# LayerNorm statistics by bn_stats, and one wide instead of two half-wide subtract and Square, in a linear-attention layer on eight cores

**Profile.** How to read it: one execution, slowest core, us unless ns; L and a number is a source line. 1 busy time by engine, 2 the same in 40 slices (tenths; PEclk the granted TensorE clock), 3 DMA queues, 4 the chain that set the end, 5 groups by cost and what they waited for, 6 DMA issues and landing times.

```text
span 754.0 us, 8562 instructions; the slowest of 8 cores (747.9 to 754.0 us)
## 1 busy us (share of the span) xinstructions
PE 523.3 (69%) x2678; PEld 249.7 (33%) x2678; DVE 303.5 (40%) x643; ACT 230.1 (31%) x441; POOL 89.4 (12%) x76
## 2 busy tenths in 40 slices
PE   0118181999999990666666666999967767777673
PEld 0003131444444440444444451244432332332221
DVE  1350515020022002555555556200027767777674
ACT  1134434376333330333333321933321111111110
POOL 0000000000002000444444430000000000000000
PEclk9999585899999996566665585599977777777776
DMA  8671302000078796000000001410001322313223
GB/s 245 220 248 57 111 28 84 1 1 1 1 227 181 129 178 199 2 1 1 1 1 1 0 12 57 140 57 1 0 1 28 57 45 40 56 29 56 44 41 57
DMA packets 14049, 49.73 MB, mean 66 GB/s; under 512 B 3728, under 2 KB 3729, under 8 KB 13878
## 3 DMA queue, kind: packets, MB, share of 16 engines
q0 software_dynamic: 2448, 16.78, 12.9%
q1 hardware_dynamic: 9254, 24.02, 9.6%
q10 hardware_dynamic: 2304, 8.39, 3.6%
HBM read 40.79 MB, written 16.78 MB: 76 GB/s over the span
## 4 chain that ended last, share of the span: by engine, by line
PE 41%; DVE 23%; issue 10%; ACT 10%; DMA 7%; another core or an unknown queue 7%; DVEq 1%; SPq 1%; ACTq 0%; POOL 0%; POOLq 0%
PE pb L436 16%; PE pb L830 8%; DMA LANDB<-wq 4%; DVE CC L934 2%; PE pb L662 2%; DVE CC L940 2%; DVE CCo L934 2%; DVE SAB L613 2%; PE pb L649 2%; DVE CCo L940 2%; PE pb L817 2%; DVE RBI L929 2%; PE pb L669 2%; PE pb L538 2%
## 5 line engine op out<-in xcount | busy, mean ns | idle before, releaser
L436 PE MATMUL pb<-XNT,WS 128*128 128x512 bf16 x512 | 118.8, 396 | 16.4 <-ACT XNT L495 16.4
L436 PEld LDWEIGHTS pb<-XNT,WS 128*128 128x128 bf16 x512 | 51.4, 101 | 81.5 <-issue 27.4
L649 PE MATMUL pb<-SAB,VO 128*128 128x256 bf16 x128 | 30.7, 359 | 56.5 <-DVE SAB L619 32.9
L489 PE MATMUL pb<-IDB,XNTM 128*128 128x128 bf16 x128 | 13.6, 271 | 73.5 <-DVE XNTM L478 49.1
L402 DVE CAST WS<-LAND 128x1024 bf16<-128x1024 f32 x20 | 16.5, 824 | 117.2 <-DMA LAND<-w 53.6
L830 PE MATMUL pb<-WS,XNT 128*128 128x512 bf16 x256 | 59.9, 389 | 0.0
L685 ACT ACTIVATE VO<-pb 64x256 bf16<-64x256 f32 x64 | 24.2, 378 | 109.0 <-PE pb L669 106.1
L538 PE MATMUL pb<-WS,XNT 128*128 128x512 bf16 x256 | 55.4, 379 | 0.0
L675 POOL TENSOR_TENSOR KVBD<-KVBD,LAMCB 128x512 bf16<-128x512 bf16 x32 | 36.8, 1150 | 138.4 <-DVE KVBD L701 67.0
L954 PE MATMUL pb<-WS,CCo 128*128 128x512 bf16 x128 | 47.6, 548 | 3.6 <-DVE CCo L940 3.4
L954 PE MATMUL pb<-WS,CC 128*128 128x512 bf16 x128 | 46.8, 536 | 3.1 <-DVE CC L940 2.8
(11 more groups left out here) (100 smaller groups left out, 778.8 us busy)
## 6 DMA issues: line engine op xcount, KB each, us to landing
y<-SGT POOLq DMA_DIRECT2D x16, 512.0 KB, 5.0
XV<-x ACTq DMA_DIRECT2D x12, 512.0 KB, 13.3
XTS<-x ACTq DMA_DIRECT2D x4, 512.0 KB, 7.8
LAND<-wq SPq DMA_DIRECT2D x4, 512.0 KB, 5.9
LANDB<-wq SPq DMA_DIRECT2D x4, 512.0 KB, 6.3
LAND<-wk SPq DMA_DIRECT2D x4, 512.0 KB, 3.9
LANDB<-wk SPq DMA_DIRECT2D x4, 512.0 KB, 3.7
LAND<-wv SPq DMA_DIRECT2D x4, 512.0 KB, 3.4
```

Source lines behind the costliest of these rows:

```text
L436: p.pe(lambda e, k=k, oc=oc, t4=t4, bank=bank, wten=wten: e.matmul(PB[bank][:], wten[:, k * 1024 + oc * 128:k * 1024 + (oc + 1) * 128], XN ...
L489: p.pe(lambda e, f=f, xn=xn, bank=bank: e.matmul(pbh(bank)[:, f * 128:(f + 1) * 128], xn[:, f * 128:(f + 1) * 128], IDB[:], start=(f == 0) ...
L649: p.pe(lambda e, pp=pp, c=c, ob=ob, ocol=ocol, w=w, i=i: e.matmul(PB[ob][:, ocol:ocol + 256], VO[:, c * 1024 + pp * 128:c * 1024 + (pp + 1 ...
```

**Old kernel.**

| | before |
|---|---|
| time, median | 756.62 us |
| profiled execution: time / span | 756.11 us / 754.0 us |
| PE busy | 523.3 us (69%) |
| DVE busy | 303.5 us (40%) |
| ACT busy | 230.1 us (31%) |
| chain of waits: PE / DVE / ACT / DMA | 41% / 23% / 10% / 7% |
| Square of a 1024-wide f32 tile (L460), mean of one | 1.06 us |
| Square of a 512-wide bf16 half (L904), mean of one | 0.63 us |

**Reference program.**

```python
def _layernorm(x, axis=-1, eps=1e-5):
    m = jnp.mean(x, axis=axis, keepdims=True)
    v = jnp.var(x, axis=axis, keepdims=True)
    return (x - m) / jnp.sqrt(v + eps)
# x: (8, 2048, 1024) f32
xn = _layernorm(x)
# attention part, on xn
q, k, v = silu(xn @ Wq), silu(xn @ Wk), silu(xn @ Wv)
o = lightning_attn(split(q), split(k), split(v), s)   # chunks of 128 tokens
mu, var = jnp.mean(o, -1, keepdims=True), jnp.var(o, -1, keepdims=True)
o = (o - mu) * jax.lax.rsqrt(var + EPS) * gamma + beta
gate = jax.nn.sigmoid(xn @ Wg1 @ Wg2)
s = o * gate @ Wo
# feed-forward part
g = silu(xn @ (W + up_aux @ (lora_up @ (lora_down @ down_aux))).T + b)
return x + s * g
```

**Modification.**

`p1_stats` takes mean and variance of a tile from two bn_stats (512 elements each) and one bn_aggr on VectorE. Before, a reduce on VectorE gave the sum, a Square with accumulation on ScalarE the sum of squares, and three one-column operations on VectorE the variance. In `p4c_A` the subtraction of the mean and the Square run once over 1024 columns in place of twice over 512, and `p4c_B` waits for the one buffer.

```diff
@@ p1_stats(t)
-        p.dve(lambda e, xt=xt, s1=s1: e.reduce_sum(
-            out=s1, in_=xt, axis=mybir.AxisListType.X),
-            reads=xb, writes=[bSUM[sl]])
-        p.act(lambda e, xt=xt, sq=sq, trash=trash: e.activation(
-            out=trash, in_=xt, func=AF.Square, accum_out=sq),
-            reads=xb, writes=[bXNTM[sl], bSUM[sl]])
-        p.dve(lambda e, s1=s1, m=m: e.tensor_scalar(
-            out=m, in0=s1, scalar1=1.0 / E, scalar2=None, op0=ALU.mult),
+        for h in range(2):
+            p.dve(lambda e, xt=xt, sl=sl, h=h: e.bn_stats(
+                out=BNS[:, sl * 12 + h * 6:sl * 12 + h * 6 + 6],
+                in_=xt[:, h * 512:(h + 1) * 512]),
+                reads=xb, writes=[bSUM[sl]])
+        p.dve(lambda e, sl=sl: e.bn_aggr(
+            out=SUMS[:, 2 * sl:2 * sl + 2],
+            in_=BNS[:, sl * 12:sl * 12 + 12]),
             reads=[bSUM[sl]], writes=[bSUM[sl]])
-        p.dve(lambda e, m=m, rs=rs: e.scalar_tensor_tensor(
-            out=rs, in0=m, scalar=-1.0, in1=m, op0=ALU.mult, op1=ALU.mult),
-            reads=[bSUM[sl]], writes=[bSUM[sl]])
-        p.dve(lambda e, sq=sq, rs=rs: e.scalar_tensor_tensor(
-            out=rs, in0=sq, scalar=1.0 / E, in1=rs, op0=ALU.mult, op1=ALU.add),
-            reads=[bSUM[sl]], writes=[bSUM[sl]])
-        p.act(lambda e, rs=rs, sd=sd: e.activation(
-            out=sd, in_=rs, func=AF.Sqrt, bias=EPS),
+        p.act(lambda e, va=va, sd=sd: e.activation(
+            out=sd, in_=va, func=AF.Sqrt, bias=EPS),
             reads=[bSUM[sl], bEPS], writes=[bSUM[sl]])
@@ p4c_A(tc)
-        for h in range(2):
-            p.dve(lambda e, tc=tc, CCt=CCt, sb_b=sb_b, h=h: e.tensor_tensor(
-                out=A(CCt, 0, h * 512, [[128, 4], [1, 128]]),
-                in0=A(VO, 0, tc * 1024 + h * 512, [[128, 4], [1, 128]]),
-                in1=A(PB[sb_b], 0, 0, [[0, 4], [1, 128]]),
-                op=ALU.subtract),
-                reads=[bVO[tc][h], bPB[sb_b]],
-                writes=[bCCt] + bCCP[par][h * 4:(h + 1) * 4])
-            p.act(lambda e, CCt=CCt, C2t=C2t, h=h: e.activation(
-                out=C2t[:, h * 512:(h + 1) * 512],
-                in_=CCt[:, h * 512:(h + 1) * 512], func=AF.Square),
-                reads=[bCCt] + bCCP[par][h * 4:(h + 1) * 4],
-                writes=[bC2s2[par][h]])
+        p.dve(lambda e, tc=tc, CCt=CCt, sb_b=sb_b: e.tensor_tensor(
+            out=A(CCt, 0, 0, [[128, 8], [1, 128]]),
+            in0=A(VO, 0, tc * 1024, [[128, 8], [1, 128]]),
+            in1=A(PB[sb_b], 0, 0, [[0, 8], [1, 128]]),
+            op=ALU.subtract),
+            reads=bVO[tc] + [bPB[sb_b]], writes=[bCCt] + bCCP[par])
+        p.act(lambda e, CCt=CCt, C2t=C2t: e.activation(
+            out=C2t[:], in_=CCt[:], func=AF.Square),
+            reads=[bCCt] + bCCP[par], writes=[bC2t])
@@ p4c_B(tc)
-                reads=[bONESB, bC2s2[par][pp // 4]], writes=[bPB[sb_st]])
+                reads=[bONESB, bC2t], writes=[bPB[sb_st]])
```

More of the change, by code:

```diff
@@ L316, in build @@
     EPSC = mk("EPSC", [128, 1], F32, offset=off["SMALL"] + 2848)
+    BNS = mk("BNS", [128, 24], F32, offset=off["SMALL"] + 2880)
     nc.const_aps.register(F32, EPS, EPSC[:])
@@ L449, in p1_stats @@
         xt, xb = xslot(t)
[L450 to L453, removed]
+        m = SUMS[:, 2 * sl:2 * sl + 1]
+        va = SUMS[:, 2 * sl + 1:2 * sl + 2]
         sd = SUMS[:, 8 + sl:9 + sl]
         yv = SUMS[:, 10 + sl:11 + sl]
-        trash = XNTM[:, sl * 1024:(sl + 1) * 1024]
-        p.dve(lambda e, xt=xt, s1=s1: e.reduce_sum(
-            out=s1, in_=xt, axis=mybir.AxisListType.X),
-            reads=xb, writes=[bSUM[sl]])
-        p.act(lambda e, xt=xt, sq=sq, trash=trash: e.activation(
-            out=trash, in_=xt, func=AF.Square, accum_out=sq),
-            reads=xb, writes=[bXNTM[sl], bSUM[sl]])
-        p.dve(lambda e, s1=s1, m=m: e.tensor_scalar(
-            out=m, in0=s1, scalar1=1.0 / E, scalar2=None, op0=ALU.mult),
-            reads=[bSUM[sl]], writes=[bSUM[sl]])
-        p.dve(lambda e, m=m, rs=rs: e.scalar_tensor_tensor(
-            out=rs, in0=m, scalar=-1.0, in1=m, op0=ALU.mult, op1=ALU.mult),
-            reads=[bSUM[sl]], writes=[bSUM[sl]])
-        p.dve(lambda e, sq=sq, rs=rs: e.scalar_tensor_tensor(
-            out=rs, in0=sq, scalar=1.0 / E, in1=rs, op0=ALU.mult, op1=ALU.add),
-            reads=[bSUM[sl]], writes=[bSUM[sl]])
-        p.act(lambda e, rs=rs, sd=sd: e.activation(
-            out=sd, in_=rs, func=AF.Sqrt, bias=EPS),
+        for h in range(2):
[6 more added lines that the diff above has]
+            in_=BNS[:, sl * 12:sl * 12 + 12]),
+            reads=[bSUM[sl]], writes=[bSUM[sl]])
+        p.act(lambda e, va=va, sd=sd: e.activation(
+            out=sd, in_=va, func=AF.Sqrt, bias=EPS),
             reads=[bSUM[sl], bEPS], writes=[bSUM[sl]])
@@ L867, in build @@
     bC2s[1].w = list(bKTM[0].w) + list(bKTM[0].r) + list(bBV.w) + list(bBV.r)
-    bC2s2 = [[Buf(), Buf()], [Buf(), Buf()]]
-    for par in range(2):
-        for h in range(2):
-            bC2s2[par][h].w = list(bC2s[par].w)
     bCCP = [[Buf() for _ in range(8)] for _ in range(2)]
```

**Outcome.** New time over old: 0.9709, so faster.

The changed kernel takes 734.45 us (median of 9 runs) against 756.63 us (median of 8 runs beside it), a ratio of 0.9709 with a 95% interval of 0.9696 to 0.9721. That is 22.2 us less.

A forecast was written before the change was run, and what follows sets the result against it. The prediction took TensorE's waits on normalisation in the first stage and the turn-taking of VectorE and ScalarE in the last as the bounds: 756.6 - 16.7 - 4 = 736 us, range 728 to 745 us.

The forecast's parts named there:

- 16.7 us in the first stage: TensorE's waits during normalisation: nine tiles on the path, each saving 1.85 us, give 16.7 us.
- 4 us in the last: Last stage, subtraction to VROW: one wide pair replaces two serial ones, saving about 4 us over 15 tiles.
- both mechanisms: First stage: less VectorE idling and fewer tiny operations, 16.7 us; last stage: one wide subtraction and Square, about 4 us.
- The saving for a tile: First stage: 2.13 us of idle VectorE and tiny operations go, 0.28 us come back, 1.85 us saved.
- the pair of bn_stats: First-stage statistics of one tile: two bn_stats at the reduce's rate, 1.25 us together.
- One tile of 1.85 us: Before the first matmul block, which otherwise waits for weight transfers: one tile on the path, saving 1.85 us.
- the two gaps: TensorE's waits before the second and third matmul blocks: four tiles on the path in each, 1.85 us saved per tile.
- the wait on transfers: After the first stage: the 50.86 us wait was expected to move along and not eat the gain.
- the way from the subtraction to VROW: Last stage, one tile: 3.67 us was to become 3.4 us with one wide subtraction and Square.
- The way to slower: bn_stats at 2 us per half tile adds 8 us, last stage gives nothing: about 765 us; slower by over 2%: 0.04.

**Why the prediction was right, and where its terms were off.**

The forecast was 736 us, from 16.7 us in the first stage and 4 us in the last. The kernel came out at 734.45 us (756.63 us before), and both mechanisms were the ones at work. That the first stage's sum came out so near, 16.8 us at the value projection, was in part luck: three errors in it cancelled, as told below.

**The main cause.** The kernel became faster because VectorE and ScalarE hand work to each other less often on paths that TensorE waits for. In the first stage a tile needed 5.25 us, 1.35 us of it with VectorE idle while ScalarE squared the tile; with bn_stats and bn_aggr (which take mean and variance on VectorE alone) it needs 3.86 us, and TensorE's gap between two matmul blocks fell from 20.90 to 14.87 us. In the last stage two pairs of subtraction and Square, each waiting for the one before, became one wide pair, and a tile's way through them fell from 3.67 to 3.26 us. With the statistics alone changed the kernel took 740.50 us against 756.79 us. With the wide subtraction and Square alone it took 751.49 us. The two gains, 16.3 and 5.3 us, add up to about the 22.2 us of the whole change.

**Sharing the gain of the first stage.** How much of it came from the Square's needless wait was tested without any new instruction: with the old reduce and Square, and only the Square's wait for the reduce taken away, the period fell to 4.07 us and the kernel to 748.50 us. That is 8.3 us of the 16.3, about half; at the value projection it was 9.9 of 16.8 us. The rest came with the new instructions, and the first tile of each gap holds most of it. Before, the rows of core 1 read:

```profile
73.55 0.07 PE pb L489
...
74.14 1.15 ACT XNTM L460 x2
...
76.14 1.28 ACT L472
...
77.74 0.17 DVE SUMS L475
```

The Square (74.14 us) stands in ScalarE's queue behind the block's evictions, the copies of its results out of the matmul's buffers, and three tiny operations and the table load for the square root (76.14 us) stand behind the Square. From the end of the block to this tile's reciprocal it was 4.2 us, with the Square's wait taken away 3.7 us, and in the changed kernel, where VectorE has done its bn_stats during the block and only the table load and the square root are left, 2.3 us. So of the 2.3 us by which the changed kernel's gap is shorter than with the wait taken away (14.9 against 17.1 us), 1.4 us lie in the first tile. Which of the things that the new instructions replace counts for how much was not tried.

**The saving for a tile was set too high.** It was put at 1.85 us, with 1.25 us for two bn_stats on the reduce's rate and 0.25 us for the aggregation. Measured, the period fell by 5.25 - 3.86 = 1.39 us; only the first tile of a gap saved as much as forecast, 1.9 us. From the start of the statistics to the square root it was 3.34 us (84.59 to 87.93 us) and is 1.89 us (72.98 to 74.87 us), where 1.50 us were forecast; the remaining 0.07 us lie between the reciprocal and the normalisation.

The two bn_stats took 1.48 us, the aggregation 0.21 us, and two hand-overs of 0.1 us, which the forecast left out, stand behind them. The term that was mis-sized is the pair of bn_stats: it took its rate from one long instruction and forgot that two shorter ones pay the fixed part twice. One bn_stats of 512 took 0.69 us, more than half of the reduce's 1.21 us, which makes 0.13 us; the other 0.10 us is the wait of the second for the first, through their common record. By the rows, a record for each half would save it, since two subtractions without a common record start 0.60 us apart; that was not tried. That the 0.13 us are a fixed part is read from other operations (the subtraction takes 0.68 us for 512 and 1.21 us for 1024 columns), for no run has a bn_stats of another width.

The Trainium skill, in "VectorE: DVE Perf Modes" (the section on the TRN2 errata), gives (N + 151) / 0.96 ns for an f32 tensor_tensor of N elements and says that operations which read from SBUF, the on-chip memory, pay a fixed cost per instruction. For N = 512 that is 0.691 us as an estimate; the trace has 0.691 us for a bn_stats of 512, so it agrees, though the page states the formula for another operation.

**The start of the first block hid a gain that was not counted.** One tile of 1.85 us was counted ahead of the first block. The block started 3.4 us earlier, as medians of the cores (55.4 to 51.9 us). On core 1 the last tile ahead of it gave 1.4 us, like the others. The other 2.0 us lie before it: before the change, two weight casts ran back to back at 35.31 us, held up by the statistics ahead of them on VectorE, and the buffers they free take the next weight transfers; after the change the casts waited for their transfers instead, and the last one of the group ended 2 us earlier. That this is the reason was read from the two traces and not tried by itself, and the amount varies: in two further kernels with the same first stage the block started at 53.1 and 52.5 us.

**The matmul blocks themselves got a little shorter.** The forecast put this at nothing. The second block took 16.4 us before and 15.9 us after, the third 16.2 and 15.8 us (medians of the cores), with TensorE's granted clock in the second at 0.84 to 0.85 before and 0.85 to 0.90 after, behind a gap that was 6 us shorter. That is 0.9 us.

So the forecast of 16.7 us came true by three errors that cancel: the two gaps gave 6.0 + 6.4 = 12.4 us and not 14.8 us, the first block's start gave 3.4 us and not 1.85 us, and the blocks gave about 1 us more. That makes 16.8 us.

**The gain was carried through the wait on transfers.** This was forecast, since the copy of x is issued only when the first stage has ended. The copy was issued 16.4 us earlier, and on core 1 the wait on transfers measured 50.40 us, where it had been 50.86 us. Of 16.8 us at the value projection 15.6 us arrived at the attention. What took the 1.2 us between them stays open; no run isolates it, and between the cores of the changed kernel the copy alone took from 50.5 to 56.8 us.

**The last stage gained 6 us and not 4.** The forecast put the way from the subtraction to VROW at 3.4 us; it measured 3.26 us, mostly because the eight sum matmuls took 0.62 us and not 0.75 us. The period of a tile fell by 0.38 us instead of 0.27 us, and the first tile of the stage, which was not counted, gained 0.5 to 0.9 us. The same page of the Trainium skill says that one large tile pays the fixed cost once and many small tiles pay it each. The trace agrees as to the instructions: the Square took 0.63 us for 512 columns and 1.06 us for 1024, the subtraction 0.68 and 1.21 us. But that is no reason to prefer the wide form here. With both halves kept and only the second subtraction's needless wait for the first Square removed, the way to VROW (the square root behind the sums) was 2.68 us and the kernel, with the new statistics, took 726.28 us, some 8 us less than with the wide form. The halves lost before because their common buffer record kept them from overlapping; the wide form recovers a part of that.

**The way to slower.** The kernel could have become slower, by the forecast, if a bn_stats of 512 took 2 us; it took 0.69 us.

**What to carry to other kernels.**

When the idle time of one engine is ended by another that only read the same data, look at what the dependency record names before replacing the instructions: separate records for separate columns gave 8 us in the first stage of the old kernel and 14 us in the last stage. An operation on an engine's in-order queue also costs where it is short, if the queue ahead of it is long, as with the Square behind a matmul block's evictions. And price two half-size instructions by their fixed cost, then ask if they can overlap on two engines: here halves that overlapped beat the wide form (2.68 against 3.26 us), and halves that did not lost to it (3.67 us).

**What the runs showed of the hardware.**

- bn_stats on 128 x 512 f32 took 0.69 us, bn_aggr of two groups 0.21 us (a reduce of 128 x 1024 f32 took 1.21 us).
- The normalisation started 0.34 us after the reciprocal ahead of it in the changed kernel (75.17 to 75.51 us) and 0.27 us in the old one (88.24 to 88.51 us), with the same two instructions at this place. By the traces it waits for two semaphores in the changed kernel, VectorE's and TensorE's, and for VectorE's alone in the old one: the buffer it writes was read by the transposes of the tile two before, and in the old kernel the Square, which wrote the same buffer, had waited for them on ScalarE. The first two tiles of the changed kernel, with no transposes before them, wait for one semaphore and start after 0.27 us, on all eight cores. So the second wait, long fulfilled, goes with 0.07 us. No run changes it alone.
- The clock: TensorE's granted clock in the last ten slices is 6 or 7 tenths before and 6 to 8 after, and its mean over the span rose from 0.794 and 0.799 on the two dies to 0.808 and 0.806. The gain of each part stayed in its own stage. In the first stage about 0.9 us of it are matmul blocks that ran at a slightly higher granted clock behind shorter gaps; that the clock is their reason is read from the rows and not tried.
